# x1 added by TensorE in two fp32r parts made by GpSimd, with the last two chunks in two banks each and the last store in two pieces

## The edit

GpSimd casts each chunk of x1 to fp32r (`x1_hi`) and subtracts that from x1 (`x1_lo`), for two chunks after the last LSTM state has been read and for the other 14 after the first batch norm. The two tiles lie where `H_hi` and `H_lo` lay. TensorE adds x1 with two fp32r matmuls against an fp32r identity where it had one fp32 matmul; two fp32 matmuls into an unused bank stand behind the first four additions. For the last two chunks batches 2 and 3 go to a second bank (0 and 1), which is filled just ahead of the third pass of chunk 14; in these two chunks ScalarE no longer waits for VectorE before it normalises. The last chunk is stored in two halves, the first from ScalarE's queue, the second from SyncE's.

```diff
--- before.py
+++ after.py
@@ -131,7 +131,11 @@
 
         H_hi = whole.tile("H_hi", [128, T, B], F32R)
         H_lo = whole.tile("H_lo", [128, T, B], F32R)
+        x1_parts = Space(nc, SB_START, 64 * KB)
+        x1_hi = x1_parts.tile("x1_hi", [128, B, D], F32R)
+        x1_lo = x1_parts.tile("x1_lo", [128, B, D], F32R)
         ident = whole.tile("ident", [128, 128])
+        ident_r = whole.tile("ident_r", [128, 128], F32R)
         a_hatT = whole.tile("a_hatT", [128, T])
         w1T = whole.tile("w1T", [128, HALVES, D])
         w2T = whole.tile("w2T", [128, HALVES, D])
@@ -223,6 +227,7 @@
         centred = sem("centred")
         eps_made, bn_root, bn_step, bn1_done, bn2_done = (
             sem(n) for n in ("eps_made", "bn_root", "bn_step", "bn1_done", "bn2_done"))
+        ident_r_made, x1_hi_out, x1_lo_out = sem("ident_r_made"), sem("x1_hi_out"), sem("x1_lo_out")
         hsum_out, hT_made, res_out = sem("hsum_out"), sem("hT_made"), sem("res_out")
         half_made, early_var_out, early_rstd_out = sem("half_made"), sem("early_var_out"), sem("early_rstd_out")
         st_out, var_out, root_out, rstd_out, neg_out, shift_out, part_a, part_b = (
@@ -673,6 +678,10 @@
         hT_bank, agg2_bank, o_bank = bank[4:6], bank[6:8], bank[4:6]
         hid_bank = [bank[0:2], bank[2:4]]
         AHEAD = 4
+        TAIL = CHUNKS - 2
+        SECOND_BANK = {TAIL: 0, TAIL + 1: 1}
+        MAIN = NB // 2
+        SPLIT_FIRST = 2
         mix_bank = bank
 
         def end_by_act(c):
@@ -744,7 +753,11 @@
 
         def mix_rows(c):
 
-            return lambda b: mix_bank[c % len(bank)][:, b * D:(b + 1) * D]
+            def rows(b):
+                second = c >= TAIL and b >= MAIN
+                return mix_bank[SECOND_BANK[c] if second else c % len(bank)][:, b * D:(b + 1) * D]
+
+            return rows
 
         def batch_norm(dve, count, which, gain, bias, done):
 
@@ -765,14 +778,19 @@
             for c in range(CHUNKS):
                 need(sp, res_out, c - SLOTS + 1)
                 sp.dma_start(xr[c % SLOTS][:, :, :], x_v[:, batches_of(c), :]).then_inc(xr_in[c % SLOTS], 16)
-            for c in range(CHUNKS):
+            for c in range(CHUNKS - 1):
                 wait_ended(sp, c)
                 sp.dma_start(out_v[:, batches_of(c), :], normed[c % RING][:, :, :]).then_inc(stored[c % RING], 16)
+            c = CHUNKS - 1
+            sp.wait_ge(part_b, CHUNKS + parts_by_dve(c))
+            sp.dma_start(out_v[:, c * NB + MAIN:(c + 1) * NB, :], normed[c % RING][:, MAIN:NB, :]).then_inc(stored[c % RING], 16)
             for k in range(RING):
-                sp.wait_ge(stored[k], 16 * (CHUNKS // RING))
+                sp.wait_ge(stored[k], 16 * (CHUNKS // RING + (k == c % RING)))
 
         def pool_gnn2(pool):
             nc.gpsimd.memset(eps[:, :], EPS).then_inc(eps_made, 1)
+            pool.wait_ge(ident_made, 1)
+            nc.gpsimd.tensor_copy(ident_r[:, :], ident[:, :]).then_inc(ident_r_made, 1)
 
             def sum_of_halves(c):
                 k = c % SLOTS
@@ -790,6 +808,14 @@
                                         ALU.subtract).then_inc(centred, 1)
                 pool.wait_ge(centred, c + 1)
                 nc.gpsimd.tensor_tensor(mine, mine, rstd[k][:, POOL1, :].to_broadcast(shape), ALU.mult).then_inc(part_b, 1)
+
+            def split_kept(c):
+                here = batches_of(c)
+                pool.wait_ge(part_a, c + 1)
+                nc.gpsimd.tensor_copy(x1_hi[:, here, :], x1[:, here, :]).then_inc(x1_hi_out, 1)
+                pool.wait_ge(x1_hi_out, c + 1)
+                nc.gpsimd.tensor_tensor(x1_lo[:, here, :], x1[:, here, :], x1_hi[:, here, :].bitcast(F32),
+                                        ALU.subtract).then_inc(x1_lo_out, 1)
 
             def third_pass(j):
                 if j + SCALED_BY_DVE < CHUNKS:
@@ -810,6 +836,12 @@
                 if j < CHUNKS:
                     sum_of_halves(j)
                 normalise(j - LN_END)
+            pool.wait_ge(hT_made, CHUNKS)
+            for c in range(SPLIT_FIRST):
+                split_kept(c)
+            pool.wait_ge(bn1_done, 1)
+            for c in range(SPLIT_FIRST, CHUNKS):
+                split_kept(c)
             pool.wait_ge(bn2_done, 1)
             for j in range(CHUNKS + END_DVE):
                 third_pass(j)
@@ -856,9 +888,19 @@
                     last = nc.tensor.matmul(o_bank[k][:, :], w2T[:, h, :], hh[k][:, h, :], start=h == 0, stop=h == HALVES - 1)
                 last.then_inc(o_made, 1)
 
+            def kept_part(c, target, lo, hi):
+                for n, part in enumerate((x1_hi, x1_lo)):
+                    nc.tensor.matmul(target, ident_r[:, :], part[:, c * NB + lo:c * NB + hi, :].rearrange("p b d -> p (b d)"),
+                                     start=n == 0, stop=False)
+
             def kept_rows(c):
-                nc.tensor.matmul(mix_bank[c % len(bank)][:, :], ident[:, :], x1[:, batches_of(c), :].rearrange("p b d -> p (b d)"),
-                                 start=True, stop=False)
+                pe.wait_ge(x1_lo_out, c + 1)
+                count = NB if c < TAIL else MAIN
+                kept_part(c, mix_bank[c % len(bank)][:, 0:count * D], 0, count)
+
+            def kept_second_half(c):
+                wait_ended(pe, len(bank) + SECOND_BANK[c])
+                kept_part(c, mix_bank[SECOND_BANK[c]][:, MAIN * D:COLS], MAIN, NB)
 
             def third_pass(c):
 
@@ -868,7 +910,7 @@
                     pe.wait_ge(scaled_by_pool, c + 1 - SCALED_BY_DVE)
                 for b in range(NB):
                     last = nc.tensor.matmul(mix_rows(c)(b), o_all[:, c * COLS + b * T:c * COLS + (b + 1) * T], ident[:, :],
-                                            start=False, stop=b == NB - 1)
+                                            start=False, stop=b == NB - 1 or (c >= TAIL and b == MAIN - 1))
                 last.then_inc(mix_made, 1)
 
             pe.wait_ge(gates_out[0], GATES_BEFORE[-1])
@@ -879,9 +921,14 @@
             pe_busy(agg2_bank[0], 6)
             for c in range(CHUNKS):
                 second_pass(c)
+            pe.wait_ge(ident_r_made, 1)
             for c in range(AHEAD):
                 kept_rows(c)
+            pe_busy(mix_bank[len(bank) - 1], 2)
             for c in range(CHUNKS):
+                if c == TAIL:
+                    for late in range(TAIL, CHUNKS):
+                        kept_second_half(late)
                 third_pass(c)
                 if c + AHEAD < CHUNKS:
                     if c + AHEAD >= len(bank):
@@ -934,11 +981,16 @@
                 c = at_chunk(j, END_ACT)
                 if c is not None:
                     ring = c % RING
-                    if end_by_act(c) < NB:
+                    if c >= TAIL:
+                        need(act, stored[ring], 16 * (c // RING))
+                    elif end_by_act(c) < NB:
                         act.wait_ge(part_b, CHUNKS + parts_by_dve(c))
                     else:
                         need(act, stored[ring], 16 * (c // RING))
                     ln_by_act(act, CHUNKS + c, ring, mix_rows(c), lambda b: normed[ring][:, b, :], range(end_by_act(c)))
+                    if c == CHUNKS - 1:
+                        act.wait_ge(part_a, CHUNKS + c + 1)
+                        act.dma_start(out_v[:, c * NB:c * NB + MAIN, :], normed[ring][:, 0:MAIN, :]).then_inc(stored[ring], 16)
                 c = at_chunk(j, START)
                 if c is not None:
                     ln_root(act, CHUNKS + c, c % RING)
```

## The computation

```python
def _layernorm(x): ...                  # over the last axis, no gain

def gnn0(x, adj, ...):                  # B=64, T=128, D=H=128
    h = relu(einsum('ts,bsh->bth', adj, x @ Wg0 + bg0))
    h = relu(einsum('ts,bsh->bth', adj, h @ Wg1 + bg1))
    for p in 1..4:                      # LSTM over windows of p steps
        last = lstm_last(Wih[p-1], Whh[p-1], bih[p-1], bhh[p-1], windows(h, p))
        h[:, p-1::p] = last             # the last step of each window is replaced
    return h

def gnn1(x, A, ...):                    # HID = 256
    A_hat = (A + I) scaled by dinv of rows and columns
    h = relu(batchnorm(einsum('nm,bmd->bnd', A_hat, x).reshape(-1, d) @ W1.T + b1))
    out = batchnorm(h @ W2.T + b2)      # over all 64 * 128 rows
    return out.reshape(b, n, -1)

x = _layernorm(x + gnn0(x, adj, ...))   # this is x1 in the kernel
x = _layernorm(x + gnn1(x, adj, ...))
```

## Baseline

| | |
|---|---|
| time before, median of 3 runs | 438.08 us (437.83 to 438.16) |
| the profiled execution | 437.69 us, span 435.6 us |
| TensorE matmul busy | 415.8 us (95%) |
| VectorE busy | 348.2 us (80%) |
| ScalarE busy | 301.9 us (69%) |
| GpSimd busy | 87.7 us (20%) |
| first batch norm finished | 370.5 us |
| second batch norm finished | 402.4 us |
| TensorE, from 402.40 to 425.20 us | 22.35 us busy of 22.80 |
| DMA, from 402.40 to 425.20 us | 0.29 of the engines' time, 105 GB/s |

### Its profile

One profiled execution on the slowest core, in us unless ns is written; L12 is line 12 of the kernel. 1 busy time (PEld: TensorE's weight loads), 2 busy tenths in 40 slices (PEclk: granted clock), 3 DMA queues, 4 the chain that ended last, 5 costly groups with the idle time before them and its releaser, 6 DMA issues.

```text
span 435.6 us, 5990 instructions
## 1 busy us (share of the span) xinstructions
PE 415.8 (95%) x2001; PEld 321.0 (74%) x2001; DVE 348.2 (80%) x776; ACT 301.9 (69%) x559; POOL 87.7 (20%) x167
## 2 busy tenths in 40 slices
PE   8899999997999999999999999999979999999992
PEld 7788888875878889999997888778845664444772
DVE  2479998898878779697886666999969997688886
ACT  3377676667758667675858555655789996984587
POOL 2444300000000000000000000226657750000662
PEclk9999999999999999999999999999999999999998
DMA  6323220000000000000000000001003210000144
GB/s 197 101 96 98 74 92 5 2 0 2 0 1 2 0 2 0 0 2 1 2 0 2 0 0 2 1 24 50 25 24 99 74 50 0 0 0 2 72 148 169
DMA packets 8462, 15.41 MB, mean 35 GB/s; under 512 B 1136, under 2 KB 1776, under 8 KB 8432
## 3 DMA queue, kind: packets, MB, share of 16 engines
q1 hardware_dynamic: 7200, 12.52, 8.9%
q0 software_dynamic: 656, 2.10, 1.3%
q10 hardware_dynamic: 576, 0.41, 0.3%
HBM read 10.83 MB, written 4.19 MB: 34 GB/s over the span
## 4 chain that ended last, share of the span: by engine, by line
PE 66%; DVE 15%; ACT 14%; issue 4%; DVEq 0%; ACTq 0%; POOL 0%; POOLq 0%
PE bank L520 8%; PE bank L521 8%; PE bank L522 8%; PE bank L856 6%; PE bank L532 5%; PE bank L534 5%; PE bank L533 5%; ACT hid L913 4%; ACT x L741 3%; PE bank L870 3%; PE bank L343 2%; PE bank L860 2%; PE bank L338 2%; PE bank L332 2%; DVE p_state L454 2%
## 5 line engine op out<-in xcount | busy, mean ns | idle before, releaser
L576 ACT ACTIVATE gate<-bank,gate_bias 128x512 f32<-128x512 f32 (+1 forms) x182 | 114.5, 668 | 50.2 <-PE bank L534 50.1
L520 PE MATMUL bank<-H_hi,w_hi 128*128 128x512 f32 (+1 forms) x182 | 71.1, 391 | 3.9 <-ACT p_gate L370 1.9
L521 PE MATMUL bank<-H_lo,w_hi 128*128 128x512 f32 (+1 forms) x182 | 70.5, 387 | 0.0
L522 PE MATMUL bank<-H_hi,w_lo 128*128 128x512 f32 (+1 forms) x182 | 70.5, 387 | 0.0
L781 POOL TENSOR_TENSOR h_sum<-H_hi,H_lo 128x512 f32<-128x512 f32 x16 | 21.5, 1351 | 236.8 <-DVE H_lo L638 229.5
L606 DVE TENSOR_TENSOR cell_in<-gate,gate 128x512 f32<-128x512 f32 (+1 forms) x32 | 21.5, 671 | 35.6 <-ACT gate L576 35.6
L532 PE MATMUL bank<-state_hi,w_hi 128*128 128x512 f32 (+1 forms) x128 | 49.0, 383 | 0.0
L534 PE MATMUL bank<-state_hi,w_lo 128*128 128x512 f32 (+1 forms) x128 | 48.8, 381 | 0.0
L533 PE MATMUL bank<-state_lo,w_hi 128*128 128x512 f32 (+1 forms) x128 | 48.7, 380 | 0.0
L582 ACT ACTIVATE cell_tanh<-cell 128x512 f32<-128x512 f32 (+1 forms) x50 | 30.5, 610 | 19.5 <-DVE cell L616 17.7
L520 PEld LDWEIGHTS bank<-H_hi,w_hi 128*128 128x128 f32 x182 | 34.2, 188 | 12.0 <-ACT p_gate L370 2.3
(11 more groups left out here) (112 smaller groups left out, 842.3 us busy)
## 6 DMA issues: line engine op xcount, KB each, us to landing
xr<-in_x_dram SPq DMA_DIRECT2D x16, 256.0 KB, 2.7
out_dram<-normed SPq DMA_DIRECT2D x16, 256.0 KB, 2.0
xs<-in_x_dram SPq DMA_DIRECT2D x15, 256.0 KB, 2.8
w_nat<-in_Wih_dram POOLq DMA_DIRECT2D x4, 256.0 KB, 3.1
w_nat<-in_Whh_dram POOLq DMA_DIRECT2D x3, 256.0 KB, 3.1
xs<-in_x_dram ACTq DMA_DIRECT2D x1, 256.0 KB, 3.1
w1T<-in_W_dram POOLq DMA_DIRECT2D x1, 128.0 KB, 2.8
w2T<-in_W_dram POOLq DMA_DIRECT2D x1, 128.0 KB, 2.9
```

What stands on the lines that cost most here:

```text
L520: nc.tensor.matmul(ps, w_hi[p - 1][0][:, g, :], in_hi, start=True, stop=False)
L521: nc.tensor.matmul(ps, w_hi[p - 1][0][:, g, :], in_lo, start=False, stop=False)
L522: last = nc.tensor.matmul(ps, w_lo[p - 1][0][:, g, :], in_hi, start=False, stop=step == 0)
L576: nc.scalar.activation(gate[x][g][:, 0:n], gate_bank_of(x, g)[:, 0:n], FUNCS[g], bias=gate_bias[:, j:j + 1]).then_inc(gates_out[x], 1)
```

## On the chip

The kernel now needs 1.0% less time.

The changed kernel takes 433.62 us (median of 6 runs, 433.2 to 435.21) where the kernel before takes 437.85 us (median of 6, 437.71 to 438.16): ratio 0.9897, interval 0.9883 to 0.9912, 4.2 us less. The forecast was 433.6 us. The profiled execution took 433.71 us, its span is 431.9 us.

What follows compares the result with a forecast made beforehand. TensorE was taken to pace the last stage at 1.75 us a chunk, falling to 1.42 us near ScalarE's limit; 438.1 - 4.0 (12 chunks) - 0.5 (the end) = 433.6 us, range 432.3 to 435.4.

Steps and rivals of the forecast that it cites:

- What bounds the stage: Last stage, from 402.4 us: TensorE's matmuls alone make the chain of waits, 1.75 us each for 12 chunks.
- The cost of the new addition: Adding x1 on TensorE: two fp32r matmuls take 0.48 us instead of 0.86, so TensorE needs 1.37 us a chunk.
- The next limit: Last stage: ScalarE needs 1.40 us a chunk, VectorE about as much; 1.42 expected, so 12 x (1.75 - 1.42) = 4.0 us saved.
- The end: Kernel's end: the 0.39 us wait of ScalarE's last two batches for VectorE goes, plus perhaps 0.1 us from smaller stores.
- The term of 0.1 us: Last stores of the kernel: their smaller size perhaps saves 0.1 us.
- What GpSimd pays: Between the batch norms: cast and subtraction, 0.62 + 1.39 us a chunk, 28 us for 14 chunks within 32 us idle.
- The way to a slower time: Second pass: splits and VectorE's work delay each other, parts 3 us late, 0.3 us more a chunk, 440 us; slower 0.04.

## Afterwards

### Why the prediction was right

**The main cause.** The third pass was paced by TensorE at 1.75 us a chunk, of which 0.86 us were the fp32 matmul that brings x1 into the bank. Two fp32r matmuls do it in 0.46 us. That takes TensorE to 1.35 us a chunk, below ScalarE's 1.39 us, and ScalarE now sets the pace. From the second batch norm's last step to the end the kernel took 33.4 us before, 29.0 us after, and 29.3 us with the fp32r parts but the old end of the kernel (last two chunks in one bank each, one last store). When the fp32r addition was lengthened by repeating one of its matmuls without effect on the result, the 29.0 us became 30.7 us with three matmuls (1.58 us a chunk) and 32.9 us with four (1.81 us); with four the kernel took 437.9 us, as before the change. Besides the repeats, only two filler matmuls ahead of the third pass were left out there.

**What bounds the stage.** The forecast read from the chain of waits that TensorE paced the third pass. Right: the chain before was TensorE's matmuls for twelve chunks, and lengthening them brought the time back.

**The cost of the new addition.** Forecast 0.48 us, from an fp32r matmul of 512 columns that took 0.24 us in the LSTM part; measured 0.46 us. The Trainium skill, "TensorE: Matmul & The Clock Gate", section "Wait — 56ns, not 53.3ns?", gives a start-to-start distance of 0.216 us for 512 columns at 2.4 GHz; this trace has 0.23 to 0.24 us for fp32r at a granted clock of 1.00, and the measurement decides.

**The next limit.** The forecast took 1.42 us a chunk, a little above the 1.40 us that ScalarE took near the end of the kernel before, where it did not wait for TensorE; measured 1.39 us. This was the step that counted. TensorE's own saving, 12 x 0.40 = 4.8 us, would have been an overestimate; 12 x (1.75 - 1.42) = 4.0 us was forecast, with 0.02 us a chunk added to the 1.40 for no stated reason. With the pace as measured, 12 x (1.75 - 1.39) = 4.3 us, and the parts without the new end brought 4.1 us of the third pass. That ScalarE is the limit was shown from both sides: with one of the two fp32r matmuls left out, 0.23 us a chunk less on TensorE, the third pass was only 0.2 us shorter (28.8 us), and with one batch less a chunk for ScalarE to normalise it was 1.0 us shorter (27.9 us), where VectorE, forecast to need about as much as ScalarE, took over at 1.35 us a chunk. TensorE, VectorE and ScalarE stand within 0.04 us a chunk of each other.

**The end.** ScalarE's last two batches had waited for VectorE to leave their bank. Forecast 0.4 us for that wait, which the second bank removes, and perhaps 0.1 us for the smaller stores. The wait was 0.39 us and went, and the new end is worth 0.3 us beside the fp32r parts. The stores brought nothing: from ScalarE's last instruction to the end of the span there were 435.6 - 433.2 = 2.4 us before and 431.9 - 429.4 = 2.5 us after, and the half store of 128 KB takes 2.0 us to land, as the whole one of 256 KB does. The term of 0.1 us was a miss, too small to matter. The Trainium skill, "DMA: Bandwidth & Descriptors", section "Anatomy of one DMA — SWDGE (gpsimd) path", has a fixed part of about 2 us, most of it for the confirmation of the write, and a part that grows with the bytes, by which 128 KB and 256 KB would take an estimated 2.3 and 2.6 us. Its figures are for another queue than the ones used here. This trace has 2.0 us for both sizes, which agrees with the fixed part and shows no growing one; what the 2.0 us are made of no run here shows.

**What GpSimd pays.** Making the two parts of x1, a cast and a subtraction for each chunk, was forecast at 28 us for 14 chunks in a free stretch of 32 us between the two batch norms; measured 26.8 us, ending 5.2 us ahead of GpSimd's next work. The forecast's price was the mean of the same operation on the weights, 1.39 us, and the subtraction took 1.27 us. VectorE was not held up: from the first to the second batch norm it is 31.88 us with and without this work beside it. The way to a slower time that the forecast named, GpSimd's and VectorE's work holding each other up, for 440 us in all, did not occur. Its price had no row behind it, and its terms, 3 us late and 0.3 us for each of 16 chunks, come to 441.4 us when put on top of 433.6.

**The total.** That 433.62 us came within 0.02 us of the 433.6 us forecast is in part luck. The forecast took 4.0 + 0.5 = 4.5 us off 438.1 us; measured were 4.2 us off 437.85 us, and 4.4 us in the third pass of the traces. The executions of the changed kernel alone spread over 2.0 us.

### What to carry to other kernels

When the work of the engine that sets the pace is cut in a pipelined stage, the gain is the distance to the next engine's pace, not that engine's own saving: read that pace where the engine runs without waiting, here the last chunks of the pass, and multiply by the chunks that the first engine had paced (here 12 x 0.36 = 4.3 us, of which 4.1 us were measured, and not 12 x 0.40 = 4.8 us). The worth of a change at the end depends on what else is changed: the new end, with second banks for the last two chunks, brought 1.1 us of the third pass while TensorE paced it and 0.3 us once it didn't. The second banks also moved two chunks' additions off TensorE's chain, which accounts for 0.7 us of the 1.1 as worked out from the chain; that share was not run by itself. To show that it is the time of one instruction that counts and not its form, repeat the instruction without effect and see whether the time comes back.

### What the runs showed of the hardware

The untouched part of the kernel ends at different times from one execution to the next. In the eight traces the first batch norm's last step starts between 370.35 and 372.28 us. Two places account for most of it, and both are of TensorE's speed.

The first is in the first microseconds. TensorE works without a gap there from 0.98 us on, yet matmuls of 128 columns take longer in one trace than in another at the same time. From 5.2 to 5.5 us (group, count, busy us, mean ns, idle us), in the kernel before:

```profile
L350 PE MATMUL bank<-adjT,xs 128*128 128x128 f32 x5 | 0.7, 275 | 0.0
```

and in the kernel in which ScalarE normalises one batch less a chunk near the end, with the same code here:

```profile
L356 PE MATMUL bank<-adjT,xs 128*128 128x128 f32 x3 | 0.8, 421 | 0.0
```

All traces begin with the long ones, 0.21 us apart, and pass to the short ones, 0.11 us apart. The first 16 of these matmuls hold the chain of waits for 1.90 us in the kernel before, 2.12 us in the changed one and 2.68 us with the lighter ScalarE. The trace's clock records begin with the full clock at 4.83, 5.77 and 6.93 us in these three, which is where the distance halves; for the time ahead of its first record the profile prints 1.00. So TensorE started at the lower level, and reached the higher one at a time that differs from one execution to the next, from 4.6 to 6.9 us in the eight traces. It is not a late load, as TensorE had no idle time there. TensorE takes up work again near 105 us, after the idle time told of next, between 104.39 and 105.46 us, in the order of those times but for two neighbours.

The second comes at 105 us. All eight kernels leave TensorE idle for about 1.9 us near 103 to 105 us, waiting for ScalarE. In the traced execution of the kernel with the addition lengthened to four matmuls the granted clock then fell to half for about 3.4 us. Its windows (window, us, busy us of TensorE, weight loads, VectorE, ScalarE, GpSimd, granted clock, DMA):

```profile
104.00:105.00 1.00, 0.00 (x0) 0.00 (x0) 0.97 (x2) 1.00 (x3) 0.00 (x0) 1.00 0.00 0
105.00:106.00 1.00, 0.63 (x2) 0.58 (x3) 0.97 (x2) 0.32 (x1) 0.00 (x0) 0.87 0.00 0
106.00:107.00 1.00, 1.00 (x4) 0.71 (x4) 0.83 (x2) 0.14 (x1) 0.00 (x0) 0.50 0.00 0
...
109.00:110.00 1.00, 1.00 (x5) 0.77 (x4) 0.97 (x2) 1.00 (x3) 0.00 (x0) 0.92 0.00 0
```

0.50 is 1.2 GHz, 1.00 is 2.4 GHz; matmuls of 512 columns were 0.43 us apart there and 0.24 us before and after. With the addition lengthened to three matmuls, after the same idle time, it stayed at full clock:

```profile
106.00:107.00 1.00, 0.79 (x4) 0.30 (x2) 0.41 (x1) 1.00 (x3) 0.00 (x0) 1.00 0.00 0
```

The clock was full there in six of the eight traces, those of before and after among them, and fell in that of the lighter ScalarE. The two executions in which it fell are the two that reached the first batch norm latest (372.27 and 372.28 us), and also the two in which the clock had first become full latest (6.75 and 6.93 us). From the end of the idle time to the first batch norm's last step they took 266.8 and 266.9 us, the other six 265.8 to 266.1 us, so the fall itself cost 0.7 to 1.1 us.

The mean granted clock, on record for all executions but the first six of the kernel before, goes with the time. With four matmuls five executions at 0.995 or 0.996 took 436.9 to 437.1 us and five at 0.992, as in the traced one, took 438.7 to 439.0 us. The kernel before has four executions at 439.5 to 439.6 us, all at 0.991 or 0.992; its others, but for the one at 0.656, took 437.5 to 438.3 us at 0.994 to 0.996. So the two groups of times are very likely executions with and without this fall, some 1.6 to 1.9 us apart together with the late start that came with it in both traces; this is read from the clocks and not shown by a trace of each group. Why it falls in some executions and not in others stays open. For a change of 0.3 us such as this one's end, the stage's own time in the trace is a better measure than a median of a few runs.
